# The attention stage of a four-part network: work moved between engines, loads reordered, waits split

## The diff under test

Only `block_a` changes. The rows are normalized by ScalarE (scale and a new `shift` = -mean * rstd), after the high parts of `coef`. The sum 1 + exp is made by ScalarE and no more by GpSimd, which multiplies its taps for the next batch after `dtu`. The loads are issued in order of use, with semaphores of their own, and GpSimd's loads of taps begin after all of x. `prepare` runs a one-column activation so that a function's table is loaded ahead. The Silu, transposes' copies and exponentials of ScalarE are interleaved anew, and the attention exponentials come ahead of `xdbl`. Some waits of TensorE are split by bank.

```diff
         @block.sync
...
+            sp.dma_start(inwT[:, :, :], a["inwT"]).then_inc(ld_in, 16)
             load_ctx(0)
+            sp.dma_start(convw[:, :, :], a["convw"]).then_inc(ld_in, 16)
+            sp.dma_start(convb[:, :], a["convb"]).then_inc(ld_in, 16)
+            load_x(0, ld_first)
+            for dst, name in ((wqT[:, :, :], "wqT"), (wkT[:, :, :], "wkT"), (bq[:, :], "bq"), (bk[:, :], "bk"), (ident[:, :], "ident")):
+                sp.dma_start(dst, a[name]).then_inc(ld_qk, 16)
...
+            for b in range(1, NB):
+                load_x(b, ld_x)
...
         @block.tensor
         def _(pe):
-            pe.wait_ge(ld_w, 16 * NW)
+            pe.wait_ge(ld_in, 16 * 3)
...
-                    pe.wait_ge(x1_done, b * 4)
+                    pe.wait_ge(x1_done, b * 4 - 1)
...
-                pe.wait_ge(xT_sb, b * 4 + 4)
+                pe.wait_ge(xT_sb, b * 4 + 1)
...
-                pe.wait_ge(dt_abs, b * 4 + 4)
-                pe.wait_ge(dt_pos, b * 4 + 4)
-                pe.wait_ge(aT_sb, b * 4 + 4)
                 for t in range(LT):
+                    pe.wait_ge(dt_abs, b * 4 + t + 1)
+                    pe.wait_ge(dt_pos, b * 4 + t + 1)
                     for k in range(KC):
+                        if t == 0:
+                            pe.wait_ge((aT_act, aT_dve)[k // 2], b * 2 + k % 2 + 1)
...
         @block.scalar
         def _(act):
...
+            def prepare(function):
+                act.activation(warm[:, :], convb[:, 0:1], function, scale=0.0)
+
...
+            def normal(b):
+                act.wait_ge(ln_step, b * 5 + 5)
+                if b:
+                    act.wait_ge(xT_ps, b * 4)
+                for t in range(LT):
+                    act.activation(xn[:, t, :], X[:, b * LT + t, :], ACT.Identity, bias=shift[:, t:t + 1], scale=rstd[:, t:t + 1]).then_inc(xn_done, 1)
...
+                for k in range(2):
+                    act.wait_ge(aT_ps, b * 4 + k + 1)
+                    act.activation(attT[:, k, :], bank[2 + k][:, :], ACT.Copy).then_inc(aT_act, 1)
                 act.wait_ge(dt_abs, b * 4 + 4)
                 act.activation(ex[:, :, :], ex[:, :, :], ACT.Exp, scale=-1.0).then_inc(sp_exp, 1)
...
+                act.activation(one[:, :, :], ex[:, :, :], ACT.Identity, bias=1.0).then_inc(sp_one, 1)
                 if b < NB - 1:
                     root(b + 1)
...
                     act.activation(coef[:, n, :], bank[2 + n][0:NSEL, :], ACT.Copy).then_inc(c_hi, 1)
...
+                if b < NB - 1:
+                    normal(b + 1)
+                    prepare(ACT.Silu)
...
         @block.vector
...
                 v.tensor_tensor(dtv[:, :, :], pos[:, :, :], ln[:, :, :], ALU.add).then_inc(dt_done, 1)
 
-                if b < NB - 1:
-                    normal(b + 1)
                 for n in range(3):
                     v.wait_ge(c_hi, b * 3 + n + 1)
...
         @block.gpsimd
         def _(g):
-            g.wait_ge(ld_ctx, 16)
+            g.wait_ge(ld_x, 16 * (NB - 1))
...
-                g.tensor_scalar(one[:, :, :], ex[:, :, :], 1.0, None, ALU.add).then_inc(sp_one, 1)
```

More of the change, by code:

```diff
@@ L156, in block_a @@
         alog = sb("alog", [P, KC, NS])
-        st, mv, rstd = sb("st", [P, 4, 6]), sb("mv", [P, 4, 2]), sb("rstd", [P, 4])
+        st, mv, rstd, shift = sb("st", [P, 4, 6]), sb("mv", [P, 4, 2]), sb("rstd", [P, 4]), sb("shift", [P, 4])
+        warm = sb("warm", [P, 1])
         xn, XT = sb("xn", [P, LT, D]), sb("XT", [P, KC, L])
@@ L170, in block_a @@
         LOW = slice(2 * NSEL // 3, NSEL)
-        ld_r, r_done, c_ps, c_hi, c_lo, coef_out, pw_done = (sem(n) for n in ("ld_r", "r_done", "c_ps", "c_hi", "c_lo", "coef_out", "pw_done"))
-        ld_x, ld_w, ld_ctx = sem("ld_x"), sem("ld_w"), sem("ld_ctx")
+        ld_r, r_done, c_ps, c_hi, c_lo, coef_out = (sem(n) for n in ("ld_r", "r_done", "c_ps", "c_hi", "c_lo", "coef_out"))
+        ld_in, ld_first, ld_x, ld_qk, ld_w, ld_ctx = (sem(n) for n in ("ld_in", "ld_first", "ld_x", "ld_qk", "ld_w", "ld_ctx"))
@@ L174, in block_a @@
         qk_ps, qk_sb = sem("qk_ps"), sem("qk_sb")
         in_ps, conv_seed, conv_step, conv_done, u_done = (sem(n) for n in ("in_ps", "conv_seed", "conv_step", "conv_done", "u_done"))
-        ln_var, ln_root = sem("ln_var"), sem("ln_root")
-        ln_step, xn_done, xT_ps, xT_sb = sem("ln_step"), sem("xn_done"), sem("xT_ps"), sem("xT_sb")
+        ln_step, ln_root, xn_done, xT_ps, xT_sb = (sem(n) for n in ("ln_step", "ln_root", "xn_done", "xT_ps", "xT_sb"))
         e_ps, row_max, att_exp, att_inv, att_done = (sem(n) for n in ("e_ps", "row_max", "att_exp", "att_inv", "att_done"))
-        aT_ps, aT_sb, o_ps, x1_done = sem("aT_ps"), sem("aT_sb"), sem("o_ps"), sem("x1_done")
+        aT_ps, aT_act, aT_dve, o_ps, x1_done = (sem(n) for n in ("aT_ps", "aT_act", "aT_dve", "o_ps", "x1_done"))
@@ L180, in block_a @@
         xd_ps, xd_sb, dt_ps, dt_abs, dt_pos = (sem(n) for n in ("xd_ps", "xd_sb", "dt_ps", "dt_abs", "dt_pos"))
-        sp_exp, sp_one, sp_ln, sp_fix, sp_sum, dt_done = (sem(n) for n in ("sp_exp", "sp_one", "sp_ln", "sp_fix", "sp_sum", "dt_done"))
-        dtu_done, du_done, stored, negA_exp, negA_done = (sem(n) for n in ("dtu_done", "du_done", "stored", "negA_exp", "negA_done"))
+        sp_exp, sp_one, sp_ln, sp_fix, dt_done = (sem(n) for n in ("sp_exp", "sp_one", "sp_ln", "sp_fix", "dt_done"))
@@ L183, in block_a @@
+        dtu_done, du_done, stored, negA_exp = (sem(n) for n in ("dtu_done", "du_done", "stored", "negA_exp"))
         block = s.enter_context(nc.Block())
-        NW = 13
+        O_BANK = (7, 0, 1, 6)
         @block.sync
         def _(sp):
[L188 to L194, removed]
@@ L195, in load_ctx, with load_x @@
             def load_ctx(b):
                 sp.dma_start(ctxT[:, :, :], a["ctxT"][b]).then_inc(ld_ctx, 16)
+            def load_x(b, loaded):
+                sp.dma_start(X[:, b * LT:(b + 1) * LT, :], a["x"][b].rearrange("(t p) n -> p t n", p=P)).then_inc(loaded, 16)
+            sp.dma_start(inwT[:, :, :], a["inwT"]).then_inc(ld_in, 16)
             load_ctx(0)
+            sp.dma_start(convw[:, :, :], a["convw"]).then_inc(ld_in, 16)
+            sp.dma_start(convb[:, :], a["convb"]).then_inc(ld_in, 16)
@@ new lines, in _ @@
+            load_x(0, ld_first)
+            for dst, name in ((wqT[:, :, :], "wqT"), (wkT[:, :, :], "wkT"), (bq[:, :], "bq"), (bk[:, :], "bk"), (ident[:, :], "ident")):
+                sp.dma_start(dst, a[name]).then_inc(ld_qk, 16)
+            for dst, name in ((xpT[:, :, :], "xpT"), (dpT[:, :], "dpT"), (dpb[:, :], "dpb"), (Dp[:, :], "Dp"), (alog[:, :, :], "alog")):
+                sp.dma_start(dst, a[name]).then_inc(ld_w, 16)
+            for b in range(1, NB):
+                load_x(b, ld_x)
@@ L204, in _ @@
                 for wait, dst, src in ((xd_sb, bc_d[b], xdbl[R:R + 2 * NS, :]),
-                                       (dt_done, dt_d[b], dtv[:, :, :]),
                                        (du_done, y0_d[b], du[:, :, :]),
-                                       (dtu_done, dtu_d[b], dtu[:, :, :])):
+                                       (dt_done, dt_d[b], dtv[:, :, :])):
                     sp.wait_ge(wait, b + 1)
@@ L211, in _ @@
                 sp.dma_start(coef_d[:, :, b * L:(b + 1) * L], coef[:, :, :].bitcast(F32)).then_inc(coef_out, 16)
+                sp.wait_ge(dtu_done, b + 1)
+                sp.dma_start(dtu_d[b], dtu[:, :, :]).then_inc(stored, 16)
             sp.wait_ge(stored, NB * 64)
@@ L227, in _ @@
                 if b:
-                    pe.wait_ge(x1_done, b * 4)
+                    pe.wait_ge(x1_done, b * 4 - 1)
+                else:
+                    pe.wait_ge(ld_qk, 16 * 5)
                 for n, w in enumerate((wqT, wkT)):
@@ L234, in _ @@
                 pe.wait_ge(xn_done, b * 4 + 4)
+                if b:
+                    pe.wait_ge(x1_done, b * 4)
                 for k in range(KC):
@@ L244, in _ @@
                     pe.matmul(bank[2 + m][:, :], qT[:, m * P:(m + 1) * P], kT[:, :], start=True, stop=True).then_inc(e_ps, 1)
+                if b == 0:
+                    pe.wait_ge(ld_w, 16 * 5)
                 pe.wait_ge(u_done, b * 4 + 4)
-                pe.wait_ge(xT_sb, b * 4 + 4)
+                pe.wait_ge(xT_sb, b * 4 + 1)
                 for k in range(KC):
@@ L250, in _ @@
                 mm.then_inc(xd_ps, 1)
+                pe.wait_ge(xT_sb, b * 4 + 4)
                 pe.wait_ge(xd_sb, b + 1)
                 for k in range(KC):
-                    pe.matmul(bank[(7, 0, 1, 6)[k]][:, :], dpT[:, k * P:(k + 1) * P], xdbl[0:R, :], start=True, stop=True).then_inc(dt_ps, 1)
+                    pe.matmul(bank[O_BANK[k]][:, :], dpT[:, k * P:(k + 1) * P], xdbl[0:R, :], start=True, stop=True).then_inc(dt_ps, 1)
                 pe.wait_ge(att_done, b * 4 + 4)
@@ L259, in _ @@
                     mm.then_inc(aT_ps, 1)
-                pe.wait_ge(dt_abs, b * 4 + 4)
-                pe.wait_ge(dt_pos, b * 4 + 4)
```

(129 more changed lines are left out.)

## The program it belongs to

```python
# first layer, per batch (4 batches of 512 rows, 512 wide; ctx is 256 wide)
query = ctx @ Wq.T + bq ; key = ctx @ Wk.T + bk            # 128 wide
x = x + layernorm(x) @ softmax(query @ key.T, axis=-1)      # (512 x 512) @ (512 x 512)
# preparation of the third layer, from ctx alone
h = in_proj_w @ ctx ; xc = causal 4-tap convolution of h
u = silu(xc + conv_b)
dt_low, B, C = split(x_proj_w @ u)
dt = softplus(dt_proj_w @ dt_low + dt_proj_b)
# kept: dt, dt * u, D * u, B, C, A = -exp(A_log)
```

## Baseline

| | before |
|---|---|
| time, median of 3 runs | 1709.99 us (1708.39 to 1712.96) |
| time of the profiled execution | 1713.56 us |
| its span | 1711.8 us |
| granted TensorE clock, mean of the span | 0.92 |
| first input projection of batches 0, 1, 2, 3 begins | 21.84, 77.52, 134.39, 190.15 us |
| first VectorE instruction of `block_b` | 247.35 us |

### Its profile

How to read it: one execution, slowest core, us unless ns; L and a number is a source line. 1 busy time by engine, 2 the same in 40 slices (tenths; PEclk the granted TensorE clock), 3 DMA queues, 4 the chain that set the end, 5 groups by cost and what they waited for, 6 DMA issues and landing times. The chain is left out here.

```text
span 1711.8 us, 26419 instructions
## 1 busy us (share of the span) xinstructions
PE 1506.1 (88%) x6484; PEld 1090.1 (64%) x6485; DVE 1191.0 (70%) x2107; ACT 917.4 (54%) x1373; POOL 1101.0 (64%) x659
## 2 busy tenths in 40 slices
PE   4897865799999999999992645999999999999996
PEld 2343334566666776676662633887888888888885
DVE  4777855688888888888877578565666666556653
ACT  3454345676666676676653645454444554445442
POOL 2321224699999999999980232666766666666664
PEclk9898976899999999999996655999999999999998
DMA  7211243389988989898897221788988888888875
GB/s 255 89 60 55 88 139 93 79 175 184 227 199 187 209 193 194 182 233 186 178 175 263 102 90 40 171 192 180 206 199 193 188 191 190 196 186 182 195 143 100
DMA packets 102784, 281.96 MB, mean 165 GB/s; under 512 B 13729, under 2 KB 16194, under 8 KB 91458
## 3 DMA queue, kind: packets, MB, share of 16 engines
q0 software_dynamic: 43520, 155.57, 45.8%
q1 hardware_dynamic: 56578, 120.95, 23.8%
q10 hardware_dynamic: 2624, 4.72, 0.8%
HBM read 151.92 MB, written 133.46 MB: 167 GB/s over the span
## 5 line engine op out<-in xcount | busy, mean ns | idle before, releaser
L1806 POOL DMA_INDIRECT out_x<-D_y,D_rows x144 | 267.0, 1854 | 88.2 <-issue 45.2
L961 POOL TENSOR_TENSOR B_E<-B_dtu,B_BC 128x512 f32<-128x512 f32 (+3 forms) x121 | 307.0, 2610 | 21.7 <-DMA B_BC<-bc_d 21.3
L967 POOL TENSOR_TENSOR B_E<-B_E,B_BC 128x1536 f32<-128x1536 f32 x64 | 230.7, 3605 | 55.4 <-DVE B_E L856 46.0
L856 DVE TENSOR_TENSOR_SCAN B_E<-bank,B_E 128x512 f32<-128x512 f32 x192 | 230.0, 1211 | 47.5 <-ACT bank L745 42.7
L745 ACT ACTIVATE bank<-B_dtv,negA 128x512 f32<-128x512 f32 x256 | 173.2, 688 | 156.6 <-DVE B_E L856 94.7
L669 PE MATMUL bank<-B_Wd,B_inter 128*128 128x512 f32 x512 | 227.0, 596 | 1.5 <-DVE B_inter L844 0.9
L1771 POOL DMA_INDIRECT D_rows<-rows_d,D_source x144 | 148.5, 1031 | 122.8 <-DMA out_x<-D_y,D_rows 68.3
L1585 PE MATMUL bank<-W_gu_hi,D_xT_hi 128*128 x580 | 211.0, 364 | 1.0 <-issue 0.9
L1586 PE MATMUL bank<-W_gu_lo,D_xT_hi 128*128 x580 | 196.8, 339 | 0.0
L1694 DVE SCALAR_TENSOR_TENSOR D_inner<-D_sil,D_rows,bank 128x128 f32<-128x128 f32 x145 | 50.2, 346 | 201.0 <-ACT D_sil L1648 156.6
L1648 ACT ACTIVATE D_sil<-bank 128x192 f32<-128x192 f32 x145 | 48.0, 331 | 259.8 <-PE bank L1591 182.8
(11 more groups left out here) (283 smaller groups left out, 3420.2 us busy)
## 6 DMA issues: line engine op xcount, KB each, us to landing
y_d<-B_E POOLq DMA_DIRECT2D x64, 1024.0 KB, 10.6
B_BC<-bc_d SPq DMA_DIRECT2D x128, 256.0 KB, 6.5
W_raw_gu<-in_wgu SPq DMA_DIRECT2D x64, 384.0 KB
W_raw_d<-in_wd SPq DMA_DIRECT2D x64, 256.0 KB
rows_d<-C_row SPq DMA_DIRECT2D x4, 1090.0 KB, 5.0
X<-in_x SPq DMA_DIRECT2D x4, 1024.0 KB, 8.8
dt_d<-A_dtv SPq DMA_DIRECT2D x4, 1024.0 KB, 3.9
y_d<-A_du SPq DMA_DIRECT2D x4, 1024.0 KB, 6.0
```

The source lines that it names most:

```text
L856: v.tensor_tensor_scan(state, dA[m % 2][:, :], E[:, s % NR, c, :], 0.0, ALU.mult, ALU.add).then_inc(s_done, 1)
L961: g.tensor_tensor(E[:, s % NR, c:end, :], dtu[:, at:at + end - c, :], spread(BC[op % NBC][:, :], end - c), ALU.mult).then_inc(dbu_done, 1)
L967: g.tensor_tensor(E[:, s % NR, 0:NW, :], E[:, s % NR, 0:NW, :], spread(BC[op % NBC][:, :], NW), ALU.mult).then_inc(prod_done, 1)
L1806: g.indirect_dma_start(a["out"], bass.IndirectOffsetOnAxis(ap=rows[i][:, ROW - 1:ROW].bitcast(U32), axis=0), ysb[:, i, :], None, compute_o ...
```

## Measured

Change in run time: -2.9%.

The changed kernel took 1662.41 us, the median of four runs (1659.98 to 1664.79), against 1710.45 us before (1708.39 to 1712.96). The ratio is 0.9708, 95% interval 0.9686 to 0.9730: 2.9% faster, 48.0 us by the medians. The profiled executions took 1713.56 us before and 1660.06 us after, 53.5 us apart, with spans of 1711.8 and 1658.2 us. The traces of the two kernels are of these executions.

The account below looks back on a forecast made before the run. No engine is full in the first stage; each batch is one chain, TensorE setting the reachable pace with 42 us of work. Start and batches, 6 + 50 + 45 + 45 + 49 = 195 us instead of 247.35, give 1658 us, range 1646 to 1672.

Parts of the forecast that it names:

- Start: First stage: first projection, waiting to 21.84 us for a load queued behind all of x, can begin near 6 us.
- The taps: First stage, batch 0: loaded last; if they arrive after batch 0 wants them, the gain falls short of 1658 us.
- Batch edges: Between batches: normalizing on ScalarE lets projection follow product at full clock, removing idle TensorE and slow matmuls, 6 to 7 us a batch.
- Inside the batch: First stage, within each batch: three waits removed give 3 to 4 us more together.
- energy-to-Silu wait: Inside the batch: a wait of 1.4 us, counted in the 3 to 4 us a batch.
- the exponentials' place: Inside the batch: exponentials stood behind the 48-row copy; moving them counted in the 3 to 4 us a batch.
- bank waits: Inside the batch: waits ahead of the attention product, counted in the 3 to 4 us a batch.
- Length of a batch: First stage: batch 0 about 50 us instead of 56, two full-edge batches 45 each, the last 49.
- the last batch: End of first stage: ends in a store that gets its data from GpSimd; falls from 57 to 49 us.
- ScalarE as the chain: First stage: 2.8 us normalizing and 1.9 us adding one exposed in all batches, about 1729 us; slower given 0.02.
- Later stages untouched: After the first stage: no change in time, so the whole gain is the first stage's 52 us.

## Review

### Why the prediction was right

The prediction forecast 1658 us, within 1646 to 1672, and 52 us of gain by a sum over the first stage; measured were 1662.4 us and 48.0 us by the medians, 54.9 us in the stage of the traced pair. The main cause of the outcome: TensorE, which sets the pace of this stage, no longer waits at the three edges between batches for VectorE, whose four normalizing instructions there had been held up by GpSimd. This is worth 19.4 to 23.3 us of the 54.9; the earlier start is worth 16.1, the new place of the attention exponentials 10.5. The runs with one part undone also carry an AND on register values in the last block, so they are compared with the changed kernel plus that AND, and by the end of the first stage, which it does not touch. Point by point, by the traces:

- **Start.** It said the first projection could begin near 6 us instead of 21.84. It began at 6.68. With the old order of loads put back alone, it began 15.9 us later and the stage ended 16.1 us later. The taps, named as the risk of that order because they are loaded last, were weighed by 39.96 us and wanted at 49.02.
- **Batch edges.** It said that VectorE's 9.22 us of normalizing ahead of the coefficient banks cost 3.25 to 5.48 us of idle TensorE and 2 to 3 us of slow clock behind it, 6 to 7 us a batch, and that both would go. Both went: the projection now follows at once and takes 7.03 us instead of 9.01 to 10.14. With normalizing put back on VectorE alone, the stage ended 23.3 us later, 7.8 for each of three edges. This is the largest single share.
- **But the 9.22 us were read as work, and they were not.** Here the prediction's mechanism was incomplete. Its sum holds because it needed only the length of the delay and not its reason. Four such instructions take 1.9 us when GpSimd is idle. They took 9.2 us because GpSimd multiplied two operands from SBUF at the same time: at the first edge one lasted 4.75 us, GpSimd's `dtu` beside it 4.51, and the other three about 1.5 us, as one product of taps each. GpSimd was slowed too, to 4.52 us for three products of taps that take 3.98 in the changed kernel. With GpSimd held back by one wait until VectorE was done, normalizing on VectorE took 1.91 us and the stage ended only 3.4 us after that of ScalarE's version; and that wait, put into the kernel before with none of the change, shortened its stage by 19.4 us, 6.5 for each edge, within the prediction's 6 to 7. So the move to ScalarE was one of two ways to end a collision: its four instructions take 2.92 us in every batch, beside a busy GpSimd as well. The Trainium skill says in "SBUF — State Buffer", section "Who interferes with whom", that VectorE and GpSimd share one pair of SBUF ports, that `tensor_scalar` is among the VectorE instructions that can take this pair, and that then the one that comes second waits for the whole instruction of the other. The trace agrees in the durations: the blocked instructions took 4.75 and about 1.5 us, GpSimd's own 4.51 and 1.5. Which ports an instruction used, no run here shows.
- **Inside the batch.** It said 3 to 4 us a batch, from the energy-to-Silu wait, the exponentials' place and the bank waits. Moving the exponentials back behind the 48-row copy cost 2.6 us a batch on average by itself (10.5 us in the stage). The other two were not run alone, so their shares are not shown.
- **Length of a batch.** It said 50, 45, 45 and 49 us; measured were 51.8, 43.5, 45.1 and 45.3. So the terms missed by +1.8, -1.5, +0.1 and -3.7 us, and the start by +0.7; they partly cancel, which is why the sum came as near as 192.4 instead of 195. The largest miss is the last batch, which the prediction let end in a store fed by GpSimd. Before, 5.8 us passed between the end of the last product (241.56 us) and the next stage. After, 1.7 us pass (190.75 to 192.42). The traces show two differences ahead of it, neither run alone: `dtv` ends 7.4 us ahead of the product's end instead of 5.9, and the store of `coef` is issued ahead of that of `dtu`.
- **ScalarE as the chain.** It gave little to this: ScalarE's normalizing (2.92 us) and its sum of one (1.91 us) exposed in every batch. Neither is exposed: TensorE is busy 42.7 of 43.5 us in batch 1 and 44.4 of 45.1 in batch 2.
- **Later stages untouched.** They took 1465.8 us against 1464.5 in the traced pair. Two of the four runs of the changed kernel took 1660 us and two 1665; only one of the first kind was traced, and where the 5 us of the others lie stays open. The traced pair shows 53.5 us and the medians 48.0, because the traced execution of the kernel before took 3.1 us more than its median and that of the changed kernel 2.4 less than its own.

The shares taken out one at a time, 16.1 for the loads, 23.3 for the edges and 10.5 for the exponentials, make 49.9 of the 54.9 us of the stage. Some 4.1 more are the shorter end of the last batch (5.8 less 1.7), seen in the traces and not run alone. That shares add up like this is not certain: ended in the kernel before, the collision was worth 19.4 us and not 23.3.

### What to carry to other kernels

When an instruction on VectorE takes a multiple of what the same one takes elsewhere in the trace, lay GpSimd's timeline beside it before moving the work: least, median and largest duration of the line show blocking that a mean hides. A wait that keeps the two apart may win nearly what a move to another engine wins (here all but 3.4 us). Where one engine sets the pace, count its idle time together with the slower matmuls behind it: here three edges with 4.25 to 4.5 us of waiting each cost 7.8 us each in the stage.

### What the hardware showed that I had not expected

TensorE's clock also fell where it hardly waited. In the changed kernel batches 1 to 3 have the same wait of 0.77 us ahead of the eight `dt` matmuls, yet these take different times (TensorE's timeline):

```profile
78.57 3.67 PE L268 MATMUL bank<-A_xdbl,A_dpT 16*128 16x512 f32 x8 [0.77 <-ACT A_xdbl L350]
...
122.06 5.31 PE L268 MATMUL bank<-A_xdbl,A_dpT 16*128 16x512 f32 x8 [0.77 <-ACT A_xdbl L350]
...
167.19 3.67 PE L268 MATMUL bank<-A_xdbl,A_dpT 16*128 16x512 f32 x8 [0.77 <-ACT A_xdbl L350]
```

In batch 2 the mean granted clock over these matmuls (122.0 to 127.4 us) is 0.68, part of the time at the lower of its two levels of 1.2 and 2.4 GHz; in batches 1 and 3 it is 1.00 there. Batch 2 is 1.6 us longer than batch 1 (45.13 against 43.50). The changed kernel with the AND on register values has 5.60 us in the same place, and the version with VectorE normalizing and GpSimd held back has 5.14 and 5.02 us in batches 1 and 3. So two versions of this stage can differ by some 1.6 us a batch with the same waits. What picks the batch is open.

Adding one took GpSimd 5.36 us for 128x2048 fp32 and takes ScalarE 1.91 us. And an AND on the register values of the last block's waits, a thing that no row shows as busy, cost about 8 us of 1473.8 in the traces.
